# Attention norms scaled on ScalarE, and the attention mix read out of PSUM by ScalarE before it is divided

## The edit

Three parts of the work are written anew, and the order of jobs on all four engines is changed.

- Norms (`tok`, `norm2`): GpSimd took the reciprocal root and then scaled the whole tile, (h - mean) * rstd. Now it takes the root and a value of one column, shift = -mean * rstd, and ScalarE scales the tile as h * rstd + shift. `beta` is added to h only after the first norm has been read.
- Mix: ScalarE read the turned reciprocals twice, once with each head mask, into `rden_t`; VectorE multiplied the mix in PSUM by them (128x512) and then added the two heads' halves (128x256). Now ScalarE reads the mix itself twice, with each head mask, into `mixed_sb`; VectorE adds the halves into `y_raw` (128x256) and multiplies by the turned reciprocals in PSUM (128x256). `rT` on TensorE waits for ScalarE's reads, and the next scores wait for VectorE's last multiply.
- `z`, the sum before the attention's own norm, has two buffers; nothing else in its computation changes.
- Orders: among others, on TensorE `v` of tiles 0 to 2 comes ahead of or between the `q` and `k` projections, `proj` comes ahead of the next `mix` in tiles 0 and 1, and the last `downb` jobs come later. From step 17 of the experts on the orders are as before.

The diff, with the lists of orders cut to the first lines of each engine's (ScalarE's to a part with expert steps too):

```diff
@@ tensor_order @@
-        ("tok", 0), ("tok", 1), ("tok", 2), ("x1T", 0), ("tok", 3), ("x1T", 1), ("tok", 4), ("x1T", 2), ("x1T", 3),
-        ("q", (0, 0)), ("k", (0, 0)), ("tok", 5), ("q", (0, 1)), ("v", 0), ("k", (0, 1)), ("v", 1), ("v", 2),
-        ("tok", 6), ("v", 3), ("x1T", 4), ("scores", 0), ("tok", 7), ("v", 4), ("mix", 0), ("rT", 0), ("x1T", 5),
-        ("scores", 1), ("x1T", 6), ("mix", 1), ("x1T", 7), ("rT", 1), ("proj", 0), ("v", 5), ("scores", 2),
-        ("q", (1, 0)), ("k", (1, 0)), ("proj", 1), ("mix", 2), ("v", 6), ("rT", 2), ("q", (1, 1)), ("scores", 3),
+        ("tok", 0), ("tok", 1), ("tok", 2), ("tok", 3), ("x1T", 0), ("x1T", 1), ("tok", 4), ("v", 0), ("x1T", 2),
+        ("x1T", 3), ("v", 1), ("q", (0, 0)), ("k", (0, 0)), ("q", (0, 1)), ("v", 2), ("k", (0, 1)), ("tok", 5),
+        ("x1T", 4), ("v", 3), ("tok", 6), ("scores", 0), ("v", 4), ("tok", 7), ("mix", 0), ("x1T", 5), ("x1T", 6),
+        ("rT", 0), ("scores", 1), ("proj", 0), ("mix", 1), ("v", 5), ("rT", 1), ("x1T", 7), ("scores", 2),
+        ("q", (1, 0)), ("proj", 1), ("k", (1, 0)), ("mix", 2), ("q", (1, 1)), ("rT", 2), ("v", 6), ("scores", 3),
...
@@ vector_order @@
-        ("tok", 6), ("x1T", 4), ("den", 0), ("tok", 7), ("mix", 0), ("den", 1), ("x1T", 5), ("x1T", 6), ("x1T", 7),
-        ("mix", 1), ("proj", 0), ("norm2", 0), ("den", 2), ("q", (1, 0)), ("proj", 1), ("mix", 2), ("k", (1, 0)),
-        ("norm2", 1), ("den", 3), ("q", (1, 1)), ("k", (1, 1)), ("mix", 3), ("proj", 2), ("x2T", 0), ("norm2", 2),
+        ("tok", 5), ("tok", 6), ("den", 0), ("tok", 7), ("mix", 0), ("x1T", 5), ("den", 1), ("x1T", 6), ("mix", 1),
+        ("x1T", 7), ("proj", 0), ("norm2", 0), ("q", (1, 0)), ("den", 2), ("mix", 2), ("proj", 1), ("norm2", 1),
+        ("den", 3), ("k", (1, 0)), ("q", (1, 1)), ("k", (1, 1)), ("proj", 2), ("mix", 3), ("x2T", 0), ("norm2", 2),
...
@@ scalar_order @@
-        ("x2T", 2), ("x2T", 3), ("scores", 5), ("logits", 0), ("sil", 0), ("split", (1, 2)), ("rT", 5), ("ah", 0),
-        ("sil", 1), ("x2T", 4), ("split", (1, 3)), ("router", 0), ("scores", 6), ("ah", 1), ("sil", 2), ("rT", 6),
-        ("sil", 3), ("ah", 2), ("x2T", 5), ("ah", 3), ("sil", 4), ("scores", 7), ("rT", 7), ("sil", 5), ("ah", 4),
+        ("split", (1, 2)), ("norm2", 4), ("sil", 0), ("mix", 5), ("split", (1, 3)), ("x2T", 4), ("ah", 0), ("sil", 1),
+        ("scores", 6), ("ah", 1), ("mix", 6), ("sil", 2), ("norm2", 5), ("sil", 3), ("router", 0), ("x2T", 5),
+        ("ah", 2), ("sil", 4), ("ah", 3), ("scores", 7), ("mix", 7), ("norm2", 6), ("sil", 5), ("ah", 4), ("norm2", 7),
...
@@ pool_order @@
-        ("tok", 0), ("tok", 1), ("tok", 2), ("beta", 0), ("tok", 3), ("q", (0, 0)), ("tok", 4), ("k", (0, 0)),
+        ("tok", 0), ("tok", 1), ("tok", 2), ("tok", 3), ("tok", 4), ("q", (0, 0)), ("k", (0, 0)), ("q", (0, 1)),
...
@@ -265,14 +268,15 @@
         e_sb = sb("e_sb", [P, 4, 2, P])
         kr = [sb(f"kr{i}", [P, DK, HALF]) for i in range(2)]
         ropec, ropes = sb("ropec", [P, 2, HALF]), sb("ropes", [P, 2, HALF])
-        z = sb("z", [P, D])
+        z = sb("z", [P, 2, D])
         den = sb("den", [P, HEADS])
         rden = sb("rden", [P, HEADS])
         rden_d = sb("rden_d", [P, D])
-        rden_t = sb("rden_t", [P, 4, DK, 2, 32])
+        y_raw = sb("y_raw", [P, DK, P])
         stat = sb("stat", [P, 3, NT, 6])
         mv = sb("mv", [P, 3, NT, 2])
         ve = sb("ve", [P, 3, NT, 1])
+        shift = sb("shift", [P, 3, NT, 1])
         rstd = sb("rstd", [P, 3, NT, 1])
         power = sb("power", [P, 1])
         offset = sb("offset", [P, 2 * IC])
@@ -307,8 +311,9 @@
         turned, roped = sem("turned"), sem("roped")
         scored, exped, den_ready = sem("scored"), sem("exped"), sem("den_ready")
         mixed, rden_ready, turned_den, y_ready = sem("mixed"), sem("rden_ready"), sem("turned_den"), sem("y_ready")
-        rden_t_ready = sem("rden_t_ready")
-        beta_ready, mix_read = sem("beta_ready"), sem("mix_read")
+        parted = sem("parted")
+        shift_ready = [sem(f"shift_ready{i}") for i in range(2)]
+        beta_ready = sem("beta_ready")
         lsub_ready, ex_ready = sem("lsub_ready"), sem("ex_ready")
         compared, ranked = sem("compared"), sem("ranked")
         comb_ready, weights_ready = sem("comb_ready"), sem("weights_ready")
@@ -417,7 +422,7 @@
                     pe.wait_ge(freed(job), before[job])
                 if place[job] >= RING:
                     pe.wait_ge(exped, count_before("scores", job))
-                    pe.wait_ge(mix_read, count_before("mix", job))
+                    pe.wait_ge(y_ready, count_before("mix", job))
 
             def quiet(job, count):
 
@@ -448,7 +453,7 @@
                     pe.wait_ge((gate_done, up_done)[src], p if p <= PREFIX else p - 1)
                 if p == PREFIX + 1:
                     pe.wait_ge(free[RING + src], total[RING + src])
-                    pe.wait_ge(mix_read, NT)
+                    pe.wait_ge(y_ready, NT)
                 for c in range(DK):
                     col = (src * DK + c) * INNER + m * P
                     last = split_product((gate_ps, up_ps)[src][buffer_of(p)], whi[e % 2][:, col:col + P],
@@ -539,6 +544,10 @@
                                              xl[:, k, half * HALF:(half + 1) * HALF], k == 0, k == DK - 1)
                     last.then_inc(ready, 1)
                 elif kind == "v":
+                    if at == 0:
+                        pe.wait_ge(wqh_ready, DK)
+                        for k in range(DK):
+                            pe.wait_ge(wql_ready[k], 1)
                     taken(pe, ("x1T", at))
                     for k in range(DK):
                         a_h, a_l = xh[:, k, at * P:(at + 1) * P], xl[:, k, at * P:(at + 1) * P]
@@ -557,7 +566,7 @@
                     if at == 0:
                         pe.wait_ge(apart_in, 16)
                     else:
-                        pe.wait_ge(mix_read, at)
+                        pe.wait_ge(y_ready, at)
                     for i in range(4):
                         nc.tensor.matmul(scores[:, i, 0:2 * P], apart[:, 0:P], apart[:, P:3 * P], start=True, stop=False)
                     left, right = (kr[half], qn[half]), (qz[half], kz[half])
@@ -587,6 +596,7 @@
                     last.then_inc(mixed, 1)
                 elif kind == "rT":
                     pe.wait_ge(rden_ready, at + 1)
+                    pe.wait_ge(parted, at + 1)
                     quiet(job, DK)
                     for c in range(DK):
                         last = nc.tensor.transpose(scores[:, c, 384:512], rden_d[:, c * P:(c + 1) * P], ident)
@@ -643,7 +653,17 @@
         def _(act_eng):
             for kind, at in act_order:
                 job = (kind, at)
-                if kind == "wsplit":
+                if kind == "tok":
+                    act_eng.wait_ge(shift_ready[0], at + 1)
+                    nc.scalar.activation(x1[:, at], h[:, at], ACT.Identity, bias=shift[:, 0, at], scale=rstd[:, 0, at])\
+                        .then_inc(x1_ready, 1)
+                elif kind == "norm2":
+                    act_eng.wait_ge(shift_ready[1], at + 1)
+                    if at >= 2:
+                        arrived(act_eng, ("x2T", at - 2))
+                    nc.scalar.activation(x2[:, at % 2], h[:, at], ACT.Identity, bias=shift[:, 2, at],
+                                         scale=rstd[:, 2, at]).then_inc(x2_ready, 1)
+                elif kind == "wsplit":
                     if at == 0:
                         act_eng.wait_ge(wqkv_in, 16)
                     nc.scalar.copy(wqh[:, at], raw[1][:, at * QKV:(at + 1) * QKV]).then_inc(wqh_ready, 1)
@@ -673,13 +693,12 @@
                     act_eng.wait_ge(scored, at + 1)
                     nc.scalar.activation(e_sb[:], scores[:, :, 0:256].rearrange("p i (y n) -> p i y n", y=2),
                                          ACT.Exp, scale=SCALE).then_inc(exped, 1)
-                elif kind == "rT":
-                    act_eng.wait_ge(turned_den, at + 1)
-                    turned = scores[:, 0:DK, 384:512].rearrange("p c (j q) -> p c j q", q=32)
+                elif kind == "mix":
+                    act_eng.wait_ge(mixed, at + 1)
+                    both = scores[:, :, 256:384].rearrange("p j (c y q) -> p j c y q", c=DK, y=2)
                     for y, own in ((0, even), (1, odd)):
-                        last = nc.scalar.activation(rden_t[:, :, :, y].rearrange("p j c q -> p c j q"), turned, ACT.Copy,
-                                                    scale=own)
-                    last.then_inc(rden_t_ready, 1)
+                        last = nc.scalar.activation(mixed_sb[:, :, :, y], both[:, :, :, y], ACT.Copy, scale=own)
+                    last.then_inc(parted, 1)
                 elif kind == "rw":
                     act_eng.wait_ge(small_in, 16 * 6)
                     nc.scalar.copy(bdown_r[:], bdown[:])
@@ -728,8 +747,8 @@
                 pool.wait_ge(var_ready[i], t + 1)
```

(77 more changed lines are left out.)

## The computation

```python
h = einsum('bnf,of->bno', patches, W) + b + pos_emb
n = layernorm(h)
q, k, v = split(einsum('btc,oc->bto', n, w_in), 3)      # 16 heads of 16
num = exp(einsum('bhqd,bhkd->bhqk', rope(q), rope(k)) / 4)
den = sum(exp(einsum('bhqd,bhkd->bhqk', q, k) / 4), -1)
y = einsum('bhqk,bhkd->bhqd', num / den, v) @ w_out.T
h = h + layernorm(y + n) * gamma + beta
m = layernorm(h)
weights = softmax(top_k(m @ router.T + rb, 4))
h = h + sum_e weights_e * (act(m @ gate_up_e.T + bias_e) @ down_e.T + down_bias_e)
```

## Where the time went without the edit

| what | value |
|---|---|
| median of 3 runs | 390.75 us (390.52 to 392.68) |
| profiled execution, its own time | 389.32 us |
| its span in the trace | 387.5 us |
| TensorE (PE) matmul busy | 362.9 us, 94% |
| VectorE (DVE) busy | 249.1 us, 64% |
| ScalarE (ACT) busy | 146.6 us, 38% |
| GpSimd (POOL) busy | 210.1 us, 54% |
| mean granted TensorE clock | 0.964 |

### Profiler output for the unedited kernel

One profiled execution on the slowest core, in us unless ns is written; L12 is line 12 of the kernel. 1 busy time (PEld: TensorE's weight loads), 2 busy tenths in 40 slices (PEclk: granted clock), 3 DMA queues, 4 the chain that ended last, 5 costly groups with the idle time before them and its releaser, 6 DMA issues.

```text
span 387.5 us, 8448 instructions
## 1 busy us (share of the span) xinstructions
PE 362.9 (94%) x3408; PEld 307.9 (79%) x3408; DVE 249.1 (64%) x486; ACT 146.6 (38%) x254; POOL 210.1 (54%) x195
## 2 busy tenths in 40 slices
PE   5889799678989999999999999999999999999996
PEld 4678677546757878898888888888888888888886
DVE  0567359986889795686756475474556556465564
ACT  1223335422664352634344244334324334333221
POOL 1639717988374264829556456545635644662321
PEclk9999969865999999999999999999999999999999
DMA  7921303013101006012022102103210000000012
GB/s 211 347 76 36 104 3 83 2 30 85 30 26 33 3 0 217 2 55 84 26 61 77 29 30 81 55 0 83 54 29 1 2 1 3 0 0 3 0 42 69
DMA packets 11387, 20.07 MB, mean 52 GB/s; under 512 B 1394, under 2 KB 3668, under 8 KB 11348
## 3 DMA queue, kind: packets, MB, share of 16 engines
q1 hardware_dynamic: 11348, 19.53, 16.7%
HBM read 18.47 MB, written 1.05 MB: 50 GB/s over the span
## 4 chain that ended last, share of the span: by engine, by line
PE 76%; DVE 9%; POOL 4%; issue 3%; SPq 2%; ACT 2%; DMA 2%; DVEq 0%; ACTq 0%
PE bank L430 9%; PE bank L431 9%; PE bank L432 9%; PE scores L430 6%; PE scores L431 6%; PE scores L432 6%; PE bank L463 5%; PE bank L465 5%; PE bank L464 5%; PE scores L464 3%; PE scores L463 3%; PE scores L465 3%; PE scores L571 3%; DMA raw<-in_x 2%; PE bank L511 1%
## 5 line engine op out<-in xcount | busy, mean ns | idle before, releaser
L783 POOL TENSOR_TENSOR halves<-first,halves 128x512 fp32r<-128x512 f32 x63 | 83.3, 1325 | 114.6 <-ACT halves L715 99.7
L709 ACT ACTIVATE first<-first 128x512 f32<-128x512 f32 x64 | 40.4, 632 | 132.5 <-DVE first L949 132.5
L430 PE MATMUL bank<-xh,whi 128*128 128x512 f32 x160 | 64.5, 403 | 1.1 <-DVE first L954 0.6
L773 POOL TENSOR_TENSOR wlo<-raw,whi 128x512 fp32r<-128x512 f32 x48 | 63.4, 1328 | 1.8 <-ACT whi L694 1.8
L949 DVE TENSOR_SCALAR first<-bank,bias 128x512 f32<-128x512 f32 x40 | 30.0, 750 | 52.2 <-PE bank L432 52.2
L431 PE MATMUL bank<-xl,whi 128*128 128x512 f32 x160 | 63.1, 394 | 0.0
L432 PE MATMUL bank<-xh,wlo 128*128 128x512 f32 x160 | 62.6, 392 | 0.0
L715 ACT CAST halves<-first 128x512 fp32r<-128x512 f32 x64 | 39.5, 619 | 24.0 <-DVE first L962 12.3
L962 DVE SCALAR_TENSOR_TENSOR first<-first 128x512 f32<-128x512 f32 x64 | 46.2, 721 | 1.4 <-DVE first L954 0.5
L463 PE MATMUL bank<-whi,halves 128*128 128x256 f32 x152 | 43.2, 284 | 0.5 <-POOL halves L783 0.5
L465 PE MATMUL bank<-whi,halves 128*128 128x256 f32 x152 | 43.0, 283 | 0.0
(11 more groups left out here) (141 smaller groups left out, 726.0 us busy)
## 6 DMA issues: line engine op xcount, KB each, us to landing
raw<-in_wffn SPq DMA_DIRECT2D x40, 256.0 KB, 2.7
raw<-in_x SPq DMA_DIRECT2D x7, 384.0 KB, 6.4
raw<-in_wffn SPq DMA_DIRECT2D x8, 260.0 KB, 2.8
out<-h SPq DMA_DIRECT2D x8, 128.0 KB, 1.8
second<-in_wtok SPq DMA_DIRECT2D x3, 256.0 KB, 3.9
raw<-in_wqkv SPq DMA_DIRECT2D x1, 768.0 KB, 7.8
raw<-in_x SPq DMA_DIRECT2D x3, 128.0 KB, 2.8
wo<-in_wo SPq DMA_DIRECT2D x1, 256.0 KB, 6.4
```

Source lines behind the costliest of these rows:

```text
L430: nc.tensor.matmul(dst, wh, xhi, start=first, stop=False)
L709: nc.scalar.activation(swish[:, at % 2], gate[:, at % 2], ACT.Silu, scale=ALPHA)\
L773: nc.gpsimd.tensor_tensor(wlo[e % 2][:, cols], source_of(e, k), whi[e % 2][:, cols].bitcast(F32), ALU.subtract).then_inc(wlo_ready, 1)
L783: nc.gpsimd.tensor_tensor(al[:, at % 4], act[:, at % 2], ah[:, at % 4].bitcast(F32), ALU.subtract).then_inc(al_ready, 1)
```

## A guess before measuring

PE was taken to bound the kernel over the span; 3.5 us less PE idle time and 3 us less low-clock loss were summed as 390.75 - 6.5 = 384.3 us, range 377.5 to 391.0 us.

## Timing with the edit

Run time went up by 0.92%.

The changed kernel took 395.42 us (median of 4 runs, 393.72 to 396.28) beside 391.16 us for the kernel before (median of 4 runs, 390.52 to 392.68). The recorded ratio of their runs is 1.0092, with a 95% interval of 1.0054 to 1.013 (the two medians alone would give 1.0109): it is slower by 0.9%, outside the range of the prediction and on its other side.

A forecast was written before the change was run, and what follows sets the result against it.

The forecast's parts named there:

- strongest way to the other side: 80 to 100 us: new waits move gaps, low clock lasts up to 8 us longer, costing 4 us: 394.5 us; slower 0.10.
- The step on VectorE's gain: 60 to 100 us: VectorE is given some 3.3 us by a smaller multiply and less hold-up beside GpSimd.
- that on PE's idle time: 60 to 100 us: PE's 8.1 us idle falls by about 3.5 us, with VectorE's gain and a shorter norm chain.
- Its first part: VectorE's mix multiply of half the elements, 0.69 to an estimated 0.42 us: 0.8 us for three tiles.
- Its second part: 60 to 100 us: about 2.5 us back on VectorE, held up less by GpSimd's long operations.
- The norm chain: Tile scalings of 1.30 us on GpSimd become an estimated 0.47 us on ScalarE; counted within PE's 3.5 us.
- The step on the clock: 60 to 100 us: fewer gaps leave about 3 us less lost to the low clock, of some 2.0 and 8.2 us.
- Expert steps: Behind 180 us: full of PE work, expected to stay as they are.

## Review

### Why the prediction was wrong

**The measured outcome, +0.9%, comes from one pair of jobs in VectorE's new list.** The changed lists put proj 2 (the sum behind tile 2's output projection) ahead of mix 3 (tile 3's mix, which TensorE waits for), behind three rotations in a row. With these two jobs alone exchanged back, the changed kernel took 390.28 us instead of 395.42 us, a ratio of 0.9964 (0.9934 to 0.9993) to the kernel before instead of 1.0092 (1.0054 to 1.013). In the profiles, TensorE's wait ahead of proj 3 falls from 3.96 to 0.88 us, and the scores of tile 4 follow those of tile 3 after 14.68 us instead of 17.29, which is 2.6 of the 5.1 us. The other half shows as less time at the low clock and shorter waits behind it (granted clock from 80 to 100 us 0.79 instead of 0.50); how much belongs to which was not separated. The place does its harm together with the other changes only: with mix 3 put late in the kernel before, that kernel took 392.57 us beside 391.32 us, a ratio of 1.0016 (0.9989 to 1.0044), though tile 4's scores followed tile 3's 2.2 us later than before. Why it costs so much less there stays open.

The prediction had no term for the order of VectorE's jobs. Its strongest way to the other side came near the measured time, at 394.5 us with a chance of a tenth, but by another path: the turned reciprocals waiting for ScalarE's reads, and the scores for VectorE's last operation. For tile 3 ScalarE's reads were over at 74.0 us and the turn began at 78.1 us, so the first wait did not bind; VectorE's last operation did bind, but because its list came to it late. That the number was near is luck in that part. The lists were in the diff: the work of the jobs ahead of mix 3 on VectorE, 97% busy from 60 to 80 us in the kernel before, could have been added up.

**The step on VectorE's gain failed, and with it that on PE's idle time.** The prediction forecast 3.3 us less VectorE work from 60 to 100 us, and from that 3.5 us less idle time of PE. VectorE was busy there for 33.6 us before (19.38 and 14.23) and for 33.2 us after (16.15 and 17.07), and over the whole span for 249.1 and 248.1 us; PE was idle for 8.1 and 8.5 us. Its first part was right: the multiply out of PSUM fell from 0.69 to 0.42 us. Its second part, 2.5 us from less waiting beside GpSimd, had the wrong culprit. It took GpSimd's tile scalings for what holds VectorE up, and a third of GpSimd's work as gone; the five scalings from 60 to 100 us were 6.2 of 32.7 us, a fifth. The copy of 1.34 us that it leaned on began at 71.38 us, after the scaling from 70.12 us was over. What ran beside it was the rotation's sum of two inputs. And a rotation multiply that lay wholly beside a scaling was not lengthened (timeline of the kernel before):

```profile
71.32 1.26 POOL L756 TENSOR_TENSOR kr<-ropec,ropes 128x512 f32<-128x512 f32 x1
...
73.25 1.22 POOL L732 TENSOR_SCALAR x<-h,mv,rstd 128x256 f32<-128x256 f32 x1
...
73.87 0.68 DVE L845 TENSOR_TENSOR ropes<-ropes,const 128x512 f32<-128x512 f32 x1
```

In the changed kernel the same multiply takes 1.22 and 1.77 us where it begins beside GpSimd's two-input operations, the rest of a weight (72.42 us, 1.27 us long) and a rotation's sum (77.22 us, 1.27 us long). It ends some 0.55 us behind each of them, at 74.24 and 79.05 us where they end at 73.69 and 78.49 us: it looks as if it waits them out and then does most of its work. The room that the scalings left was filled by just these, moved up beside the rotations. Over the first 200 us the update of h and the mix are 2.7 and 2.2 us shorter in sum, and the rotations' second multiply and the copy of `rden_d` are 1.7 and 1.0 us longer. The Trainium skill, GPSIMD Engine Reference, section 1, Specifications, says that GpSimd's SBUF interfaces are shared with VectorE, with contention for VectorE instructions with two SBUF inputs or in a 2-port mode. This trace agrees for the multiply with two SBUF inputs; its neighbour that reads PSUM stays at 0.67 us beside the same operations. On GpSimd's side it was nearly always the two-input operations that did it. GpSimd's one-input operations did it seldom and less: the add of mix 3 in the kernel before took 0.87 instead of 0.42 us as it began 0.09 us behind a head mask of the rotation, and in the old work with the new orders a copy took 0.51 instead of 0.29 us as it began 0.18 us behind a scaling.

**The norm chain gave less than it was counted on for.** The prediction counted on a shorter norm chain as part of its 3.5 us. ScalarE's scaling was put at 0.47 us, from a read of PSUM with one pointer operand; from SBUF with two pointer operands it took 0.60 us, and GpSimd's extra column operation 0.29 us. Root, shift and scaling take 0.62 + 0.29 + 0.60 = 1.5 us, where root and scaling took 0.65 + 1.30 = 1.9 us: 0.4 us won for each tile. The Trainium skill, ScalarE: Activation LUTs, section What ACT_TABLE_LOAD costs, gives 186 ns + 0.833 ns for each element of a row and some 93 ns for each pointer operand. An estimate from that page is 0.585 us for 256 elements and two pointers, and the trace agrees with its 0.599 us. ScalarE also switches its table 10 times in the first 200 us, 8 times before, at 1.28 us each.

**The step on the clock failed with the gaps.** The prediction let fewer gaps give back 3 us of low clock. PE's idle time did not fall, and from 60 to 100 us the clock lost 13.2 us (20 x 0.16 + 20 x 0.50) instead of 10.2. What the clock alone is worth stays open. With 13 idle matmuls added to the changed kernel the mean clock rose from about 0.954 to 0.977 and the kernel took 394.59 us, 0.8 us less and within the spread of both; but those matmuls cost some of what the clock gave back, so the 3 us are neither confirmed nor refuted. The stretches show both cases. From tile 1's to tile 3's scores the kernel before and the same kernel with mix 3 late have the same jobs in the same order up to there, and took 17.8 us at a granted clock of 0.81 and 18.2 us at 1.00: in these two executions the lower clock cost nothing. The changed kernel took 20.2 us for that stretch at 0.66, with PE busy for 19.75 us of it. The changed kernel with mix 3 put back, whose order is the same up to there, took 16.4 us at 0.90, and with the turn of tile 3's reciprocals moved forward as well 17.9 us at 0.81. So part of the clock is no property of the change at all, and the profile's difference of 6.8 us between the two spans overstates the 4.3 us between the medians.

**A second loss, argued but not tested.** Behind tile 7's scores all profiled kernels with the new orders and the new work needed 1.5 to 3.3 us more than the 266.7 us of the old kernel, and the kernel before with mix 3 late, with the old orders there, needed 266.7 us. One wait stands out in that part of the changed kernel, that for the second half's expert weights, in front of their turn:

```profile
173.08 0.61 PE L633 MATMUL scores<-const,comb_r 128*96 128x128 f32 x4 [1.34 <-DVE comb_r L938]
```

In the old kernel TensorE does not wait there, and in the changed kernel with mix 3 moved the wait is the same, 1.3 to 1.4 us. Expert steps were predicted to stay as they are; this part of them did not.

**What is left of the forecast gain.** With the pair exchanged the new work and orders are 0.4% faster than the old kernel (0.1 to 0.7%), about 1.4 us by the ratio and 1.0 us between the medians, against 6.5 us forecast. The old work in the new orders took 408.15 us and the new work in the old orders 397.74 us, so gain and loss can't be shared out between work and orders. For both swaps some jobs had to be given places in ScalarE's list that neither kernel has, and this may be part of their loss.

### What to carry to other kernels

When static orders change, add up on the busiest engine the work that now stands ahead of each job that others wait for; one exchange of neighbours was worth 1.3% here, more than the 0.4% that all the other changes together brought. Before counting on relief from moved work, look for an instance in the trace where the two operations overlap and see which one is lengthened, and ask what will move into the room. A lower granted clock can cost nothing while TensorE has idle time left, and several us once its matmuls fill the stretch: look at TensorE's busy time beside the clock before pricing it, and shorten the wait that the timeline names first.

### What the runs showed of the hardware

- The same stretch of the same jobs took 17.8 us at a granted clock of 0.81 and 18.2 us at 1.00, with TensorE busy for 16.8 and 15.1 us of it. In the changed kernel and the two with mix 3 put back it took 16.4 us at 0.90, 17.9 us at 0.81, and 20.2 us at 0.66 with TensorE busy for 98% of it.
- The granted clock varies between executions of the same instructions: 0.81 and 1.00, and 0.66, 0.81 and 0.90, for that stretch from tile 1 to tile 3.
- VectorE's 128x512 multiply of two SBUF tiles took 0.68 us beside a GpSimd TENSOR_SCALAR, and 1.22 and 1.77 us where it began 0.60 and 0.06 us behind the start of a GpSimd TENSOR_TENSOR of 1.27 us; it ended some 0.55 us behind that. A copy of 128x256 took 0.29 us at its shortest and 1.34 us beside a TENSOR_TENSOR.
